# Which batches of an adapter kernel are multiplied raw, how their y is transposed, and by which queue it moves

**Profile.** How to read it: one execution, slowest core, us unless ns; L and a number is a source line. 1 busy time by engine, 2 the same in 40 slices (tenths; PEclk the granted TensorE clock), 3 DMA queues, 4 the chain that set the end, 5 groups by cost and what they waited for, 6 DMA issues and landing times.

```text
span 73.8 us, 1130 instructions
## 1 busy us (share of the span) xinstructions
PE 66.7 (90%) x406; PEld 53.2 (72%) x406; DVE 41.9 (57%) x102; ACT 28.8 (39%) x59; POOL 1.2 (2%) x10
## 2 busy tenths in 40 slices
PE   3995698999999999999869999999999999999930
PEld 1322134543699998999558999998689999999920
DVE  1000000227988999979993998699842379241620
ACT  3400003347768997369069990301500320240000
POOL 6000000000000000000000000000000000000000
PEclk9999999999999999999999999999999999999998
DMA  0479899999999999997701442006014420520141
GB/s 3 139 173 309 284 418 418 386 418 424 413 409 409 409 411 400 409 407 307 293 13 29 98 103 63 0 0 284 4 40 92 96 60 0 195 98 0 53 161 71
DMA packets 6919, 15.30 MB, mean 208 GB/s; under 512 B 769, under 2 KB 3329, under 8 KB 6913
## 3 DMA queue, kind: packets, MB, share of 16 engines
q1 hardware_dynamic: 6768, 14.97, 54.9%
q10 hardware_dynamic: 144, 0.26, 1.1%
HBM read 12.08 MB, written 2.10 MB: 192 GB/s over the span
## 4 chain that ended last, share of the span: by engine, by line
PE 71%; DMA 12%; SPq 9%; issue 3%; DVE 1%
PE ps_o L509 31%; DMA wc_raw<-in_wcT_dram 12%; PE ps_o L526 8%; PE ps_t L509 8%; PE ps_y L491 4%; PE ps_y L492 4%; PE ps_y L493 4%; SPq L175 3%; PE ps_yT L491 3%; PE ps_y L480 3%; SPq L170 3%; PE ps_yT L493 2%; PE ps_yT L492 2%; SPq L184 2%; PE ps_yT L502 1%
## 5 line engine op out<-in xcount | busy, mean ns | idle before, releaser
L509 PE MATMUL ps_o<-yT_hi,az_hi 128*128 128x256 f32 x64 | 18.2, 284 | 0.0
L509 PE MATMUL ps_o<-yT_lo,az_hi 128*128 128x256 f32 x64 | 17.9, 279 | 0.0
L509 PE MATMUL ps_o<-yT_hi,az_lo 128*128 128x256 f32 x64 | 17.9, 279 | 0.0
L509 PEld LDWEIGHTS ps_o<-yT_hi,az_hi 128*128 128x128 f32 x64 | 12.0, 188 | 0.1
L509 PEld LDWEIGHTS ps_o<-yT_hi,az_lo 128*128 128x128 f32 x64 | 12.0, 188 | 0.1
L509 PEld LDWEIGHTS ps_o<-yT_lo,az_hi 128*128 128x128 f32 x64 | 12.0, 188 | 0.0
L357 DVE TENSOR_TENSOR wc_lo<-wc_raw,wc_hi 128x1024 fp32r<-128x1024 f32 x10 | 11.8, 1218 | 0.0
L415 DVE SCALAR_TENSOR_TENSOR o_sb<-ps_o,rest_raw,xT_raw 128x256 f32<-128x256 f32 x16 | 7.2, 477 | 6.0 <-PE ps_o L526 6.0
L364 DVE TENSOR_TENSOR yT_lo<-ps_yT,yT_hi 128x512 fp32r<-128x512 f32 x4 | 2.7, 687 | 13.6 <-ACT yT_hi L266 13.6
L279 ACT CAST wc_hi<-wc_raw 128x1024 fp32r<-128x1024 f32 x10 | 10.0, 1057 | 0.0
L480 PE MATMUL ps_y<-wc_raw,xT_raw 128*128 128x512 f32 x16 | 8.1, 617 | 1.6 <-DMA wc_raw<-in_wcT_dram 1.6
(11 more groups left out here) (61 smaller groups left out, 106.1 us busy)
## 6 DMA issues: line engine op xcount, KB each, us to landing
wc_raw<-in_wcT_dram SPq DMA_DIRECT2D x15, 512.0 KB, 13.7
xT_raw<-in_xT_dram SPq DMA_DIRECT2D x3, 512.0 KB, 13.0
out_dram<-o_sb SPq DMA_DIRECT2D x3, 512.0 KB, 3.2
rest_raw<-in_rest_dram SPq DMA_DIRECT2D x2, 512.0 KB, 10.3
yT_raw<-y_turn SPq DMA_DIRECT2D x16, 64.0 KB, 2.1
rest_raw<-in_rest_dram SPq DMA_DIRECT2D x1, 534.0 KB, 9.2
wc_raw<-in_wcT_dram SPq DMA_DIRECT2D x2, 256.0 KB, 3.5
out_dram<-o_sb SPq DMA_DIRECT2D x4, 128.0 KB, 2.0
```

Source lines behind the costliest of these rows:

```text
L509: last = mm(bank[:, 0:N2], stat[:, n, c, :], mov[pair][:, c].rearrange("p b s -> p (b s)"), start=(c == 0 and k == 0), stop=(stop and c == ...
```

**Old kernel.**

| | before |
|---|---|
| time, median of 3 | 75.76 us |
| the profiled execution | 75.46 us, span 73.8 us |
| TensorE matmul busy | 66.7 us (90%), granted clock 0.997 |
| VectorE, ScalarE busy | 41.9 us (57%), 28.8 us (39%) |
| first matmul of y | at 6.29 us; idle 0.84 us before it and 0.72 us before the one at 9.13 us, both until part of the first adapter landed |
| TensorE idle after 11.4 us | one wait of 0.95 us at 36.63 us, before the y of batch 5 |
| adapter loads of 512 KB, from issue to landing, median | 13.7 us on SyncE's queue |
| y blocks of 64 KB, from issue to landing, median | 2.1 us, 16 issues from 38.9 to 58.2 us, all on SyncE's queue |
| x of batch 0 (256 KB, ScalarE's queue), from issue to landing | 2.7 us |

**Task.**

```python
y = einsum('bij,bkj->bik', x, w[adapter_ids])      # 8 batches, 128 x 512, one 512 x 512 adapter each
q = y[:, 107:127, :].mean(axis=1)
routing = softmax(q @ router_W.T + router_b)       # 8 experts
base = y @ W.T + b
t = einsum('bsd,erd->bser', y, A)                  # 8 experts of rank 16
lora = einsum('bser,eor,be->bso', t, B, routing) * 2.0
out = x + base + lora
```

**Patch.** The first adapter is loaded in two halves (4 KB per partition) where it came in pieces of one, one and two chunks. x of batch 1 goes on ScalarE's queue once the first half has landed. Batch 3 is raw too (`RAW` 4), and only batches 0 and 1 are transposed by TensorE (`ON_PE` 2); batches 2 to 7 are turned in blocks, the blocks of batch 2 moved by ScalarE's queue, those of 3 to 7 by SyncE's. TensorE's order is changed: y of batch 3 comes after the first output block of pair 0, y of batch 2g+2 whole ahead of `project_t(g)`, and y of batch 2g+3 behind `base(g, 0)`. There are 12 warm-up matmuls where there were 10.

```diff
--- before.py
+++ after.py
@@ -29,9 +29,9 @@
     SECOND = FIRST + 2 * D
     THIRD = SECOND + 2 * D
     N2 = 2 * S
-    RAW = 3
-    WARM_UPS = 10
-    ON_PE = 4
+    RAW = 4
+    WARM_UPS = 12
+    ON_PE = 2
     T = 32
     NT = P // T
     assert S == P and C == 4 and B == 8
@@ -97,8 +97,7 @@
         b_raw = rest_raw[:, FIRST + D:SECOND]
 
         x_in = [sem(f"x{b}_in") for b in range(2)] + [sem(f"x_pair{g}_in") for g in range(1, PAIRS)]
-        first_wc_in = [sem(f"wc0_in{n}") for n in range(3)]
-        wc_in = [[sem(f"wc{b}_in{n}") for n in range(2)] for b in range(1, B)]
+        wc_in = [[sem(f"wc{b}_in{n}") for n in range(2)] for b in range(B)]
         rest_in = [sem(f"rest{n}_in") for n in range(3)]
         stored = [sem(f"stored{g}") for g in range(PAIRS - 1)]
         last_stored = [sem(f"last_stored{c}") for c in range(C)]
@@ -154,14 +153,18 @@
         def x_arrived(b):
             return x_in[b if b < 2 else b // 2 + 1]
 
-        def wc_arrived(b, c):
-            return first_wc_in[min(c, HALF)] if b == 0 else wc_in[b - 1][c // HALF]
-
         def y_bank(b):
-            return ps_yT if b >= ON_PE and b % 2 else ps_y
+            return ps_yT if b % 2 else ps_y
 
         def halves_split(b, h):
             return 2 * (b - RAW) + h + 1
+
+        def move_blocks(queue, b):
+            queue.wait_ge(y_turned, b - ON_PE + 1)
+            for n in range(NT):
+                queue.dma_start(yT_raw[b % 2][:, n].rearrange("p c s -> p (c s)"),
+                                y_turn[b % 2][n * T:(n + 1) * T].rearrange("p k c s -> p k (c s)"))\
+                    .then_inc(yT_in[b - ON_PE], 16)
 
         block = ctx.enter_context(nc.Block())
 
@@ -171,10 +174,10 @@
                 ids, engines=[mybir.EngineType.SP], min_val=0, max_val=NADAPT - 1,
                 skip_runtime_bounds_check_because="each load of an adapter checks its own address against the table")
 
-            def load_wc(b, chunks):
-                sp.dma_start(wc_raw[:, b, chunks, :].rearrange("p c o -> p (c o)"),
-                             wcT[bass.ds(a[b], 1), :, chunks, :].rearrange("a p c o -> (a p) (c o)"))\
-                    .then_inc(wc_arrived(b, chunks.start), 16)
+            def load_wc(b, h):
+                sp.dma_start(wc_raw[:, b, half_of(h), :].rearrange("p c o -> p (c o)"),
+                             wcT[bass.ds(a[b], 1), :, half_of(h), :].rearrange("a p c o -> (a p) (c o)"))\
+                    .then_inc(wc_in[b][h], 16)
 
             def load_x(g):
                 sp.dma_start(xT_raw[:, 2 * g:2 * g + 2].rearrange("p b c s -> p (b c s)"),
@@ -183,41 +186,33 @@
             def load_rest(n, cols):
                 sp.dma_start(rest_raw[:, cols], rest[:, cols]).then_inc(rest_in[n], 16)
 
-            load_wc(0, slice(0, 1))
-            load_wc(0, slice(1, HALF))
-            load_wc(0, half_of(1))
-            sp.dma_start(flat(xT_raw[:, 1]), flat(xT[0, :, 1])).then_inc(x_arrived(1), 16)
-            load_wc(1, half_of(0))
-            load_wc(1, half_of(1))
+            for b in range(2):
+                load_wc(b, 0)
+                load_wc(b, 1)
             load_x(1)
-            load_wc(2, half_of(0))
+            load_wc(2, 0)
             load_rest(0, slice(0, FIRST))
-            load_wc(2, half_of(1))
+            load_wc(2, 1)
             load_rest(1, slice(FIRST, SECOND))
             load_rest(2, slice(SECOND, THIRD))
-            load_wc(3, half_of(0))
-            load_wc(3, half_of(1))
+            load_wc(3, 0)
+            load_wc(3, 1)
             for g in range(2, PAIRS):
                 load_x(g)
                 for b in (2 * g, 2 * g + 1):
-                    load_wc(b, half_of(0))
-                    load_wc(b, half_of(1))
+                    load_wc(b, 0)
+                    load_wc(b, 1)
+
             def store(g):
                 for c in range(C):
                     sp.wait_ge(o_ready[c], g + 1)
                 sp.dma_start(out[g], o_sb[:, g].rearrange("p c b s -> p c (b s)")).then_inc(stored[g], 16)
 
-            def move_blocks(b):
-                sp.wait_ge(y_turned, b - ON_PE + 1)
-                for n in range(NT):
-                    sp.dma_start(yT_raw[b % 2][:, n].rearrange("p c s -> p (c s)"),
-                                 y_turn[b % 2][n * T:(n + 1) * T].rearrange("p k c s -> p k (c s)"))\
-                        .then_inc(yT_in[b - ON_PE], 16)
-
+            move_blocks(sp, 3)
             for g in range(1, PAIRS - 1):
                 store(g - 1)
-                move_blocks(2 * g + 2)
-                move_blocks(2 * g + 3)
+                move_blocks(sp, 2 * g + 2)
+                move_blocks(sp, 2 * g + 3)
             store(PAIRS - 2)
             for c in range(C):
                 sp.wait_ge(o_ready[c], PAIRS)
@@ -275,7 +270,7 @@
 
             def hi_wc(b):
                 for h in range(2):
-                    act.wait_ge(wc_arrived(b, HALF * h), 16)
+                    act.wait_ge(wc_in[b][h], 16)
                     copy(flat(wc_hi[b % 2][:, half_of(h), :]), flat(wc_raw[:, b, half_of(h), :]))\
                         .then_inc(wc_hi_ready, 1)
 
@@ -295,29 +290,28 @@
             act.dma_start(flat(xT_raw[:, 0]), flat(xT[0, :, 0])).then_inc(x_arrived(0), 16)
             act.wait_ge(warm_ready, 1)
             nc.scalar.activation(junk[:], warm[:, 0:1], ACT.Exp)
+            act.wait_ge(wc_in[0][0], 16)
+            act.dma_start(flat(xT_raw[:, 1]), flat(xT[0, :, 1])).then_inc(x_arrived(1), 16)
 
             copy_y(0, ps_y)
             hi_yT(0)
             copy_y(1, ps_o[3])
+            hi_yT(1)
             hi_az(0)
-            hi_yT(1)
             hi_az(1)
             hi_az(2)
             hi_b()
-            copy_y(2, ps_y)
+            exponent(0)
             hi_az(3)
-            exponent(0)
+            hi_tsT(0)
+            move_blocks(act, 2)
             hi_az(4)
-            hi_tsT(0)
-            hi_yT(2)
-            hi_x(3)
-            hi_wc(3)
             hi_x(4)
             hi_wc(4)
-            copy_y(3, ps_y)
-            hi_yT(3)
+            hi_yT(2)
             hi_x(5)
             hi_wc(5)
+            hi_yT(3)
             for g in range(1, PAIRS - 1):
                 exponent(g)
                 hi_tsT(g)
@@ -326,8 +320,7 @@
                         act.wait_ge(y_done, b - 1)
                         hi_x(b)
                         hi_wc(b)
-                hi_yT(2 * g + 2)
-                hi_yT(2 * g + 3)
+                    hi_yT(b - 2)
             exponent(PAIRS - 1)
             hi_tsT(PAIRS - 1)
 
@@ -350,8 +343,8 @@
                 tt(flat(xT_lo[b % 2]), flat(xT_raw[:, b]), flat(xT_hi[b % 2]).bitcast(F32), ALU.subtract)\
                     .then_inc(xT_lo_ready, 1)
 
-            def lo_wc(b):
-                for h in range(2):
+            def lo_wc(b, halves=range(2)):
+                for h in halves:
                     part_h = half_of(h)
                     dve.wait_ge(wc_hi_ready, halves_split(b, h))
                     tt(flat(wc_lo[b % 2][:, part_h, :]), flat(wc_raw[:, b, part_h, :]),
@@ -418,54 +411,58 @@
 
             nc.vector.memset(warm[:], 0.0).then_inc(warm_ready, 1)
             lo_yT(0)
+            lo_yT(1)
             lo_az(0)
-            lo_yT(1)
             dve.wait_ge(rest_in[0], 16)
             router_parts(0)
             lo_az(1)
+            turn(2)
+            logits(0)
             lo_az(2)
-            lo_b()
-            logits(0)
-            lo_az(3)
             dve.wait_ge(mask_ready, 1)
             routing(0)
+            lo_b()
+            lo_tsT(0)
+            lo_az(3)
+            turn(3)
             lo_az(4)
-            lo_tsT(0)
-            lo_yT(2)
-            lo_x(3)
-            lo_wc(3)
+            lo_x(4)
             for b in range(2):
                 dve.wait_ge(x_arrived(b), 16)
             finish(0, 0)
             finish(0, 1)
-            lo_x(4)
             lo_wc(4)
+            lo_yT(2)
             finish(0, 2)
+            lo_x(5)
+            finish(0, 3)
             lo_yT(3)
             for g in range(1, PAIRS):
+                ahead = 2 * g + 2 < B
                 router_parts(g)
-                finish(g - 1, 3)
-                if 2 * g + 3 < B:
-                    lo_wc(2 * g + 3)
+                if ahead:
+                    lo_wc(2 * g + 3, (0,))
+                    turn(2 * g + 2)
+                    lo_wc(2 * g + 3, (1,))
                 logits(g)
-                if 2 * g + 3 < B:
-                    lo_x(2 * g + 3)
                 routing(g)
-                if 2 * g + 2 < B:
-                    turn(2 * g + 2)
                 lo_tsT(g)
-                if 2 * g + 3 < B:
+                if ahead:
                     turn(2 * g + 3)
+                finish(g, 0)
                 if 2 * g + 4 < B:
                     lo_x(2 * g + 4)
                     lo_wc(2 * g + 4)
-                finish(g, 0)
                 finish(g, 1)
-                if 2 * g + 2 < B:
```

(44 more changed lines are left out.)

**Outcome.** Slower: a run takes 11.1% more time than it did.

The changed kernel takes 84.23 us (median of 12 runs, 84.04 to 85.88); the kernel before took 76.61 us on the same chips (12 runs, 75.46 to 78.53). The medians stand at 1.10; with the runs left out that lie over 1.5% above the fastest of their own kernel, the ratio is 1.111, 95% interval 1.105 to 1.118: slower by 11%.

A forecast was written before the change was run, and what follows sets the result against it. TensorE was taken to bound the kernel; 0.2 - 0.95 - 0.3 + 3.2 + 0.7 gave about +2.8 us, the chain +2.2 us. Taking 2.3 us, it predicted 78.1 us, range 75.3 to 79.2 us.

The forecast's parts named there:

- the wait ahead of pair 1: TensorE, there at about 34.9 us, idles 3.2 us until the y of batch 3 is ready.
- The start: At the kernel's start: gains about 0.3 us, as the first adapter's second half shares its queue with fewer pieces.
- TensorE's work hardly changes: On TensorE: raw batch 3 costs 1.1 us more, two transposes save 0.9 us, net +0.2 us.
- The blocks of batch 3 land only when the loads end, about 36.5 us: On SyncE's in-order queue: blocks issued at about 28 us wait behind loads flowing until about 36.5 us.
- The first product of pair 1 starts at about 38.1 us: At pair 1 on TensorE: blocks land at about 36.5 us, and splitting them takes 1.4 us more.
- the 1.4 us for high and low: Ahead of pair 1: splitting batch 3's landed blocks into high and low parts takes 1.4 us.
- 0.7 us idle ahead of the last pair: At the last pair: y takes 6.5 us, output work behind it only 5.7 us; TensorE idles about 0.7 us.
- the 0.95 us ahead of batch 5: On TensorE ahead of batch 5: the earlier kernel's wait of 0.95 us goes away.
- +2.2 us by laying the chain out; I take 2.3 us: Whole kernel: following the chain gives +2.2 us, adding the terms about +2.8 us; 2.3 us was taken.
- A stage that ends 3.1 us later: At pair 1: the stage ends 3.1 us later than before, less the 0.95 us wait that goes.
- the sum: Whole kernel: 0.2 - 0.95 - 0.3 + 3.2 + 0.7, about +2.8 us.

**Why the prediction was wrong.**

The direction and the place were right: slower, by a wait ahead of pair 1, because y blocks are stuck at loads. The size was wrong, and the time, 84.2 us, lay outside the range of 75.3 to 79.2 us. The main cause of the measured outcome is that the blocks of batches 2 and 3 are moved while the loads still run. With the last 2.5 MB of loads put behind the blocks of batch 3, and nothing else changed, the kernel took 78.3 us (77.0 us at the lowest) instead of 84.2 us (84.0 us). The late x of batch 1 is the rest: with both put back the kernel took 75.9 us, the time of before (75.8 us beside it).

The step that failed is the wait ahead of pair 1, forecast at 3.2 us with nothing behind it. It was 4.93 us, and the slow clock behind it cost 2.8 us more. The start, forecast as a gain of 0.3 us, lost 2.2 us.

Point by point:

- **"TensorE's work hardly changes": right.** The raw y of batch 3 took at most 3.6 us (24.47 to 28.07 us) where 3.9 us was forecast, and two transposes of 0.44 us went.
- **"The start should gain about 0.3 us": wrong, it lost 2.2 us.** This step failed outright. It looked at the first adapter only, and not at x of batch 1, which goes out only when half of the first adapter has landed, at 7.04 us, in the middle of the loads; before, it went out at 4.43 us on SyncE's queue and took 5.5 us. It landed 6.45 us after its issue, so of the 3.6 us that it came later, 2.6 us are the later issue. The same 256 KB of x of batch 0 had taken 2.7 us with little beside it. Batch 1 began at 13.53 us instead of 11.32 us. With x of batch 1 back on SyncE's queue right behind the first adapter, and nothing else changed, the kernel took 82.05 us, 2.2 us less; batch 1 then began at 11.16 us, and with the last loads moved too at 11.71 us, so no gain of 0.3 us is shown. The Trainium skill, "DMA: Bandwidth & Descriptors", section "Issuing engines are not separate DMA queues", says that transfers issued by different engines run on the same 16 DMA engines and interleave. The trace agrees: the DMA engines were busy at a share of 1.00 from 6 to 11.4 us.
- **"The blocks of batch 3 land only when the loads end, about 36.5 us": right in the mechanism, 1.9 us short in the time.** Issued at 28.85 us and later, three of the four landed at 36.3 to 36.8 us, but the last at 38.4 us; with x of batch 1 put back it was 38.3 us although issued 2 us earlier. Why the last block comes that much later is not shown.
- **"The first product of pair 1 starts at about 38.1 us": wrong, 41.40 us.** Part of it is the last block, above. The other part is that the 1.4 us for high and low were read as if ScalarE stood ready at the landing. It did not: its program first wants the blocks of batch 2, which also landed late (37.05 us), and then 2.4 us of preparation for batch 5, so it came to batch 3 at 40.10 us, 1.7 us after the last block. With that preparation ahead of the wait the kernel took 81.1 us, 3.1 us less. So a wait forecast at 3.2 us was 4.93 us, even though TensorE arrived 1.6 us later than forecast. With x of batch 1 put back TensorE arrived at 34.3 us, 0.6 us earlier than forecast, and waited 5.46 us; the blocks of batch 2 then came at 34.8 us, early enough for the preparation to cost nothing.
- **A term was missing: the granted clock.** The prediction put it at nothing without a word; no row of before showed it low behind a wait, as there was no long wait there. Behind 4.93 us of idle time it was 0.50, and 24 instructions that take 2.84 us took 5.68 us (2.93 + 2.75). With TensorE kept busy in the wait by matmuls that nothing uses it stayed at 1.00, and the kernel took 83.7 us in the median and 82.4 us at the lowest.
- **"0.7 us idle ahead of the last pair": right,** it was 0.92 us; and the 0.95 us ahead of batch 5 went, as forecast.
- **"+2.2 us by laying the chain out; I take 2.3 us": lower than its own terms.** A stage that ends 3.1 us later, less 0.95 us, is 2.15 us only without the 0.7 us ahead of the last pair; with it, it is 2.85 us, the same as the sum. This was small beside the rest.

The sum as it came, over the span: 1.4 us behind when it arrives at pair 1 (at 36.47 us TensorE has done what it had done at 36.63 us before, less the 1.54 us of pair 1's first product and logits), + 4.9 us of wait, + 2.8 us of clock, - 0.95 us, + 0.9 us: 9.1 us, against 8.8 us measured.

**What to carry to other kernels.**

Here a transfer issued while a long run of loads was under way waited for what lay ahead of it in its own queue, and on another queue it was still slowed by the loads: before moving work onto DMA, look at whether the loads have ended by then, and issue the loads that are needed last behind it. Look too at what a transfer waits for before it is issued: x of batch 1 lost more by that than by its queue. When a transfer is late, follow the program order of each engine that consumes it; 2.4 us of work between two such waits added to the delay here, and moving it ahead of them gave 3.1 us back. And add to a forecast wait on TensorE the slower clock that may come behind it: 2.8 us behind a wait of 4.9 us here.

**What the runs showed of the hardware.**

- A transfer beside full loads: 256 KB on ScalarE's queue took 6.45 us against 2.7 us before the loads had built up; on the loads' own queue, right behind the first adapter, it took 5.5 to 6.3 us. Four blocks of 64 KB on ScalarE's queue in the change, issued 0.6 us apart, landed 1.5 to 1.8 us apart (7.3, 8.1, 9.0 and 10.1 us after their issue), and had a median of 2.3 us once the loads were nearly through. They were slowed, but not held to the end: with x of batch 1 back on SyncE's queue they were in at 34.8 us, those on SyncE's queue behind the loads at 38.3 us.
- Issuing four blocks kept ScalarE's queue for 2.6 us (24.98 to 27.58 us), 0.62 us each. ScalarE finished two short operations on tsT in that time (to 25.6 us) and then computed nothing for 2.0 us.
- Short waits differed in what they did to the clock. Behind 2.0 us of idle time ahead of batch 1 in the profile of the change, and behind 1.9 us ahead of pair 1 with batch 5 prepared first, it stayed at 1.00; behind waits of 2.7 to 3.1 us ahead of batch 1 in the profiles of three other kernels (last loads moved, TensorE kept busy, batch 5 first) it read 0.50 to 0.63 in the stretch from 14 to 16 us.
